# Attention slots of a fused kernel: the projection of the last query tile and the output projection's units placed in other slots

## The chip, the cores and the metric

The kernel runs on one core of a Trainium2 chip. The metric is the device time of that core in microseconds (us), as the median of several executions.

## The reference, cut to what matters

Eight items, each a sequence of 320 tokens (192 rows of a generated state-space kernel and 128 rows of text) by 512 features, pass through three stages: the state-space kernel generation, an attention layer and a feed-forward layer with ternary weights. The attention layer, which the change touches, is:

```
h = concatenate([h, txt], axis=1)                     # (8, 320, 512)
x = layernorm(h)
q = (x @ Wq.T), 32 heads of 16;  k, v = (x @ Wk.T), (x @ Wv.T), 8 heads of 16, each used by 4 query heads
weights = softmax(0.25 * q . k)
attn = weights . v                                    # (8, 320, 512)
h = h + attn @ Wo.T + bo
```

## The kernel before, in words

The attention stage (`attention_phase`) handles one of the 8 items (a batch b) after the other as a software pipeline, written out by hand for each engine. The work of a batch is cut into four **slots** p = 0 to 3, one for each pair of key heads, and a slot into ten **units**. Slot p of batch b holds work of several stages at once. In each unit TensorE (PE) first computes the "rows", two matmuls of 128 queries by 320 keys into the one PSUM tile `R`, for the slot two ahead (L812); VectorE (DVE) takes their maxima (`maximum`, L1100), which the softmax needs, and frees `R` for the next unit's rows. Then PE computes two transposed score tiles `ST` of the present slot (L833), whose exponentials ScalarE (ACT) takes (L1024). After these two, each unit has room for extra work, which a table in `step` of the PE program places. Its pieces are:

- `W(gp, ch)`: the exponentials times the values of the slot before, into `OA` (L849, L851). ACT copies the two results out (`copy_outputs`, L1009).
- `T(c)`: transposes of the next batch's x (L864), in slot 0. `V(i)`: the next batch's values (L889), in slot 1.
- `Q(n, c)`: a quarter of the projection of tile n for the next batch (L879). Tile 0 is the keys, tiles 1 to 4 are the queries. Four quarters accumulate in the PSUM tile `PJ`. After the fourth the result is split into three bf16 parts: ACT copies part 1 (`part1`, L995), DVE subtracts it from `PJ` (`rest1`, L1094) and so frees `PJ`, ACT rounds the rest (`part2`, L999), POOL subtracts again (`part3`, L1067). SyncE's queue (SP) then stores the three parts in DRAM (`store_parts`, L727) and loads them back in another layout as the stacked queries of the rows and scores (`load_queries`, L736).
- `O(s, c)`: a quarter of the output projection of the batch before for token tile s (96, 96 and 128 tokens, L902). It accumulates in the same `PJ`. After the fourth quarter DVE adds the residual (`add_residual`, L1124), which frees `PJ`.

So Q, O, T and V all use the one tile `PJ`, in the order of the program, and each waits until DVE or ACT has emptied it. In the same way `invert` (L1115) takes reciprocals of the softmax sums in units 6 to 9 of each slot on DVE, and `normalise` (L1072) multiplies on POOL. Each engine runs its list in program order, so a wait holds back everything behind it in that engine's list. The extra work of slots 2 and 3 before the change is, by unit:

```
slot 2: u0 Q(3,0)       u1 W W         u2 W Q(3,1)  u3 Q(3,2)         u4 Q(3,3)  u5 W W
        u6 W O(0,0)     u7 O(0,1)      u8 O(0,2)    u9 O(0,3)
slot 3: u0 Q(4,0)       u1 W W         u2 W Q(4,1)  u3 Q(4,2) Q(4,3)  u4 W W
        u5 W O(1,0) O(1,1)             u6 O(1,2) O(1,3)   u7 -   u8 O(2,0) O(2,1)   u9 O(2,2) O(2,3)
```

The batches run from b = -1 to 8. Slots 2 and 3 hold both Q and O in b = 1 to 6; b = -1 and 0 have no output projection yet, b = 7 and 8 no query projection any more. The functions that the diff touches:

## Time and profile before

| | us |
|---|---|
| median of three runs | 1165.39 |
| lowest and highest run | 1162.63, 1165.93 |
| the profiled execution's own time | 1162.09 |
| its span | 1159.8 |
| PE busy | 919.1 (79%) |
| DVE busy | 726.3 (63%) |
| ACT busy | 591.2 (51%) |

The attention stage lies between about 210 us and 875 us of the span. A busy time says how long an engine worked, not that it set the pace; for that one follows the starts of the unit's first matmuls, since each unit begins with the rows (L812).

### The profile page before, as it was taken

How to read it: one execution, taken by the hardware profiler on the slowest of the kernel's cores; microseconds unless marked ns; L12 is line 12 of the kernel's file. 1: busy time of each engine (PE TensorE's matmuls, PEld its weight loads, DVE VectorE, ACT ScalarE, POOL GpSimd, SP SyncE). 2: the span in 40 equal slices, each digit the busy share in tenths (PEclk: the TensorE clock that was granted, in tenths of full speed). 3: DMA queues.
4: the chain of work that ended last, by engine and by line, in shares of the span. 5: the costliest groups of instructions: out<-in, count | busy, mean ns of one | idle time of the engine just before them, and what ended most of it. 6: DMA issues, size and time to landing. Idle time of an engine off the chain costs nothing. (4 is left out here: it accounts for less than half of the span.)

```text
span 1159.8 us, 19722 instructions
## 1 busy us (share of the span) xinstructions
PE 919.1 (79%) x7038; PEld 472.3 (41%) x7068; DVE 726.3 (63%) x1225; ACT 591.2 (51%) x814; POOL 234.3 (20%) x247
## 2 busy tenths in 40 slices
PE   4029812557989999999999999997952699999996
PEld 3028712323444444454443444432311354545453
DVE  6975584245566566666666666666321788888883
ACT  4833336204555455455454554544502477777775
POOL 3189430000001010011010100100002224243420
PEclk9559956757989999999999999998876799999998
DMA  5380086222334434343333433423125011222211
GB/s 187 117 335 0 1 326 254 68 68 63 96 98 119 121 105 127 92 135 101 108 114 102 149 100 98 121 75 102 54 79 211 20 56 63 72 64 73 63 63 37
DMA packets 74365, 122.82 MB, mean 106 GB/s; under 512 B 7808, under 2 KB 41408, under 8 KB 73280
## 3 DMA queue, kind: packets, MB, share of 16 engines
q1 hardware_dynamic: 72176, 113.60, 31.0%
q0 software_dynamic: 2128, 8.39, 1.9%
q8 instruction: 41, 0.67, 0.3%
q14 instruction: 20, 0.16, 0.0%
HBM read 82.44 MB, written 39.19 MB: 105 GB/s over the span
## 5 line engine op out<-in xcount | busy, mean ns | idle before, releaser
L1100 DVE TENSOR_REDUCE attention_mx<-attention_R 128x2 f32<-128x640 f32 x320 | 263.6, 824 | 217.0 <-PE attention_R L812 215.0
L812 PE MATMUL attention_R<-attention_ks,attention_qs 96*128 96x320 bf16 x640 | 148.3, 315 | 50.8 <-DVE attention_mx L1100 33.1
L1024 ACT ACTIVATE attention_pr<-attention_ST 128x640 f32<-128x640 f32 x160 | 112.2, 703 | 136.3 <-PE attention_ST L833 135.6
L1024 ACT ACTIVATE room<-attention_ST 128x640 f32<-128x640 f32 x160 | 112.3, 703 | 113.5 <-PE attention_ST L833 111.2
L833 PE MATMUL attention_ST<-attention_qs,attention_ks 98*128 98x320 bf16 (+1 forms) x768 | 144.3, 309 | 0.6 <-ACT room L1024 0.6
L812 PEld LDWEIGHTS attention_R<-attention_ks,attention_qs 96*128 96x128 bf16 x640 | 47.7, 99 | 177.5 <-DVE attention_mx L1100 112.5
L1067 POOL TENSOR_TENSOR attention_qp<-attention_rr,attention_qp 128x320 bf16<-128x320 f32 x40 | 31.7, 791 | 391.1 <-ACT attention_qp L999 391.1
L902 PE MATMUL attention_PJ<-woT,attention_aT 128*96 128x512 f32 (+1 forms) x192 | 98.7, 628 | 13.7 <-POOL attention_aT L1072 10.4
L879 PE MATMUL attention_PJ<-room,wqT 128*128 128x320 f32 x256 | 94.1, 468 | 3.5 <-DVE attention_rr L1094 2.2
L1115 DVE RECIPROCAL room<-room 128x80 f32<-128x80 f32 x128 | 80.8, 639 | 9.8 <-DMA room<-outs_scratch 9.8
L1264 PE MATMUL ffn_PG<-gT,ffn_xqT 128*128 128x512 bf16 x302 | 81.4, 391 | 3.9 <-issue 1.2
L1264 PE MATMUL ffn_PU<-uT,ffn_xqT 128*128 128x512 bf16 x317 | 84.2, 387 | 0.3 <-issue 0.2
L1433 DVE SCALAR_TENSOR_TENSOR ffn_hid<-ffn_PU,ffn_sc,ffn_sg 128x512 f32<-128x512 f32 x80 | 59.9, 749 | 36.7 <-ACT ffn_sg L1357 35.2
L1312 PE MATMUL ffn_PD<-ffn_dT,ffn_hqT 128*128 128x512 bf16 x311 | 75.5, 386 | 5.3 <-ACT ffn_hqT L1344 4.8
L833 PEld LDWEIGHTS attention_ST<-attention_qs,attention_ks 98*128 98x128 bf16 (+1 forms) x768 | 59.1, 102 | 47.1 <-issue 16.0
L433 PE MATMUL ssm_pk<-ssm_facU,ssm_facL 128*64 128x64 f32 x384 | 29.5, 231 | 58.1 <-DVE ssm_facL L317 54.0
L1072 POOL TENSOR_TENSOR attention_aT<-attention_aT,room 128x320 f32<-128x320 f32 x32 | 27.5, 860 | 218.8 <-DVE room L1115 218.8
L1344 ACT COPY ffn_hqT<-ffn_PH 128x1024 bf16<-128x1024 bf16 x40 | 40.3, 1008 | 36.8 <-PE ffn_PH L1272 36.8
L1337 ACT ACTIVATE ffn_hid<-ffn_hid,cst,ffn_sc 128x1024 f32<-128x1024 f32 x40 | 49.4, 1234 | 17.0 <-DVE ffn_sc L1455 17.0
L1357 ACT ACTIVATE ffn_sg<-ffn_PG,ffn_sc 128x512 f32<-128x512 f32 x80 | 53.9, 675 | 7.7 <-PE ffn_PU L1264 7.7
L879 PEld LDWEIGHTS attention_PJ<-room,wqT 128*128 128x128 f32 x256 | 43.9, 198 | 29.2 <-issue 14.6
L902 PEld LDWEIGHTS attention_PJ<-woT,attention_aT 128*96 128x96 f32 (+1 forms) x192 | 29.8, 175 | 52.1 <-issue 33.2
(228 smaller groups left out, 1493.2 us busy)
## 6 DMA issues: line engine op xcount, KB each, us to landing
outs_scratch<-room SPq DMA_DIRECT2D x32, 320.0 KB, 5.0
parts_scratch<-attention_qp SPq DMA_DIRECT2D x40, 240.0 KB, 4.3
room<-in_L_ffn_w_down_dram SPq DMA_DIRECT2D x8, 1024.0 KB, 8.4
attention_qs<-parts_scratch SPq DMA_DIRECT2D x32, 240.0 KB
attention_qs<-parts_scratch SPq DMA_DIRECT2D x32, 160.0 KB
room<-outs_scratch SPq DMA_DIRECT2D x32, 160.0 KB
attention_aT<-outs_scratch SPq DMA_DIRECT2D x32, 160.0 KB
ffn_ha<-h_scratch SPq DMA_DIRECT2D x20, 256.0 KB, 3.5
```

The source lines that it names most:

```text
L812: ins = mm(R[:, k, 0:SEQ], qsf[p][0:KR, 128 * t:128 * t + 128], ks[par][0:KR, 2 * p + t // 10, :], start=True, stop=True)
L833: ins = mm(o, ks[par][:, g, c0:c0 + cn], qs[p][:, GRP * gp + 2 * u + h, :], start=True, stop=True)
L879: ins = mm(PJ[:, 0:SEQ], w, xT[:, c, :], start=(c == 0), stop=(c == 3))
L902: ins = mm(PJ[0:tn, :], aT[par][:, c, t0:t0 + tn], P["woT"][:, c, :], start=(c == 0), stop=(c == 3))
L1024: nc.scalar.activation(pr[p % 2][:, unit // 2, 2 * (unit % 2):2 * (unit % 2) + 2, :], ST[n % 2][:, :, 0:SEQ], ACT.Exp).then_inc(c_e.sem, 1)
L1100: nc.vector.reduce_max(mx[p % 2][:, 2 * i:2 * i + 2], R[:, :, 0:SEQ], axis=AX.X).then_inc(c_mr.sem, 1)
L1115: ins = nc.vector.reciprocal(part, part)
L1264: ins = mm(ps[n % 2][:], xqT[par][:, c, :], P[w][:, c, 512 * n:512 * n + 512], start=(c == 0), stop=(c == 3))
L1312: ins = mm(PD[:], hqT[par][:, k, :], dT[:, k, :], start=(k == 0), stop=(k == 15))
L1337: A(hid[par][:, h], hid[par][:, h], ACT.Identity, scale=sc[par][:, IH:IH + 1], bias=P["cst"][:, 0:1]).then_inc(c_ht1.sem, 1)
L1357: A(sg[n % 2][:], PG[n % 2][:], ACT.Silu, scale=sc[par][:, SXG:SXG + 1]).then_inc(c_si.sem, 1)
L1433: stn(hid[par][:, 512 * n:512 * n + 512], PU[n % 2][:], s(SXU), sg[n % 2][:], ALU.mult, ALU.mult).then_inc(c_mu.sem, 1)
```

## The change

Tile 4 of the queries, projected in slot 3 before, is projected in slot 2 behind tile 3. The first output tile O(0, .), whose four quarters lay in units 6 to 9 of slot 2, is put into units 8 and 9, two quarters in each. The other two output tiles are laid over units 3 to 9 of slot 3. The new table:

```
slot 2: u0 Q(3,0) Q(3,1)   u1 W W   u2 W Q(3,2)    u3 Q(3,3)        u4 W W   u5 Q(4,0) Q(4,1)
        u6 W Q(4,2)        u7 Q(4,3)               u8 O(0,0) O(0,1)          u9 O(0,2) O(0,3)
slot 3: u0 -               u1 W W   u2 W           u3 O(1,0) O(1,1) u4 W W   u5 O(1,2) O(1,3)
        u6 W               u7 O(2,0) O(2,1)        u8 -                      u9 O(2,2) O(2,3)
```

With it go ACT's two casts and DVE's `rest1` of tile 4 (ACT in units 7 and 8, DVE in unit 8, of slot 2), POOL's `part3` of tile 4 (slot 2, ahead of `normalise`), SP's store of its parts (slot 2, between the store of the outputs and `load_x`), and DVE's residual of the second output tile (from unit 7 to unit 6 of slot 3). The first output tile now waits until all five `rest1` of the batch are done; before, it waited for four of them and the second output tile for the fifth.

```
@@ -778,7 +778,7 @@
                             load_shifts(b1, p1)
                         if has(k3):
                             load_queries(b3, p3)
-                        if p and has(1):
+                        if p in (1, 2) and has(1):
                             store_parts(b + 1, p + 1)
                         if p == 0 and has(1):
                             store_parts(b + 1, 0)
@@ -789,6 +789,8 @@
                             store_parts(b + 1, 1)
                         if p == 0 and has(-1):
                             load_residual(b - 1)
+                        if p == 2 and has(1):
+                            store_parts(b + 1, 4)
                         if p == 2 and has(2):
                             load_x(b + 2)
                     if has(-1):
@@ -873,8 +875,6 @@
                             wait(pe, c_r1, c_r1.this(b, n))
                         if n == 3:
                             wait(pe, c_v, c_v.this(b))
-                        if n == 4 and has_before:
-                            wait(pe, c_h1, c_h1.this(b - 2, 1))
                     w = P["wqT"][:, c, 128 * (n - 1):128 * n] if n else P["wkT"][:, c, :]
                     ins = mm(PJ[:, 0:SEQ], w, xT[:, c, :], start=(c == 0), stop=(c == 3))
                     if c == 3:
@@ -897,8 +897,8 @@
                             wait(pe, c_an, c_an.this(b))
                         else:
                             wait(pe, c_h1, c_h1.this(b, s))
-                        if has_after and s < 2:
-                            wait(pe, c_r1, c_r1.this(b + 2, 4 + s))
+                        if has_after and s == 0:
+                            wait(pe, c_r1, c_r1.this(b + 2))
                     ins = mm(PJ[0:tn, :], aT[par][:, c, t0:t0 + tn], P["woT"][:, c, :], start=(c == 0), stop=(c == 3))
                     if c == 3:
                         ins.then_inc(c_wo.sem, 1)
@@ -940,39 +940,56 @@
                                     Q(1, 0), Q(1, 1)
                                 elif unit == 8:
                                     Q(1, 2), Q(1, 3)
-                            elif p < 3:
+                            elif p == 1:
                                 if unit == 0:
-                                    Q(p + 1, 0)
+                                    Q(2, 0)
                                 elif unit == 1:
                                     W(0, 0), W(0, 1)
                                 elif unit == 2:
-                                    W(0, 2), Q(p + 1, 1)
+                                    W(0, 2), Q(2, 1)
                                 elif unit == 3:
-                                    Q(p + 1, 2)
+                                    Q(2, 2)
                                 elif unit == 4:
-                                    Q(p + 1, 3)
+                                    Q(2, 3)
                                 elif unit == 5:
                                     W(1, 0), W(1, 1)
                                 elif unit == 6:
                                     W(1, 2)
                                 if unit >= 6:
-                                    V(unit - 6) if p == 1 else O(0, unit - 6)
-                            else:
+                                    V(unit - 6)
+                            elif p == 2:
                                 if unit == 0:
-                                    Q(4, 0)
+                                    Q(3, 0), Q(3, 1)
                                 elif unit == 1:
                                     W(0, 0), W(0, 1)
                                 elif unit == 2:
-                                    W(0, 2), Q(4, 1)
+                                    W(0, 2), Q(3, 2)
                                 elif unit == 3:
-                                    Q(4, 2), Q(4, 3)
+                                    Q(3, 3)
                                 elif unit == 4:
                                     W(1, 0), W(1, 1)
                                 elif unit == 5:
-                                    W(1, 2), O(1, 0), O(1, 1)
+                                    Q(4, 0), Q(4, 1)
                                 elif unit == 6:
+                                    W(1, 2), Q(4, 2)
+                                elif unit == 7:
+                                    Q(4, 3)
+                                else:
+                                    O(0, 2 * unit - 16), O(0, 2 * unit - 15)
+                            else:
+                                if unit == 1:
+                                    W(0, 0), W(0, 1)
+                                elif unit == 2:
+                                    W(0, 2)
+                                elif unit == 3:
+                                    O(1, 0), O(1, 1)
+                                elif unit == 4:
+                                    W(1, 0), W(1, 1)
+                                elif unit == 5:
                                     O(1, 2), O(1, 3)
-                                elif unit == 8:
+                                elif unit == 6:
+                                    W(1, 2)
+                                elif unit == 7:
                                     O(2, 0), O(2, 1)
                                 elif unit == 9:
                                     O(2, 2), O(2, 3)
@@ -1036,25 +1053,34 @@
                                     A1(1)
                                 elif unit == 9:
                                     A2(1)
-                            elif p < 3:
+                            elif p == 1:
                                 if unit == 2:
                                     O(0)
                                 elif unit == 4:
-                                    A1(p + 1)
+                                    A1(2)
                                 elif unit == 5:
-                                    A2(p + 1)
+                                    A2(2)
                                 elif unit == 6:
                                     O(1)
-                                elif unit == 9 and p == 1 and has(1):
+                                elif unit == 9 and has(1):
                                     values(b + 1, 1 - par)
+                            elif p == 2:
+                                if unit == 2:
+                                    O(0)
+                                elif unit == 3:
+                                    A1(3)
+                                elif unit == 4:
+                                    A2(3)
+                                elif unit == 6:
+                                    O(1)
+                                elif unit == 7:
+                                    A1(4)
+                                elif unit == 8:
+                                    A2(4)
                             else:
                                 if unit == 2:
                                     O(0)
-                                elif unit == 3:
-                                    A1(4)
-                                elif unit == 4:
-                                    A2(4)
-                                elif unit == 5:
+                                elif unit == 6:
                                     O(1)
                 batches(act, step)
 
@@ -1074,10 +1100,10 @@
                 def step(b, par, has):
                     for p in range(NP):
                         bo, paro, po, ko = group(b, par, p, -2)
-                        if has(1):
+                        if p < 3 and has(1):
                             part3(b + 1, p + 1 if p else 0)
-                        if p == 0 and has(1):
-                            part3(b + 1, 1)
+                        if p in (0, 2) and has(1):
+                            part3(b + 1, 2 * p if p else 1)
                         if has(ko):
                             normalise(bo, paro, po)
                 batches(pool, step)
@@ -1133,13 +1159,15 @@
                                 maximum(br, pr_, unit)
                             if unit == 0 and has(km):
                                 shifts(bm, pm)
-                            if has(1) and (p, unit) in ((0, 6), (1, 5), (2, 5), (3, 4)):
-                                rest1(b + 1, (0, 2, 3, 4)[p])
+                            if has(1) and (p, unit) in ((0, 6), (1, 5), (2, 4)):
+                                rest1(b + 1, (0, 2, 3)[p])
+                            if p == 2 and unit == 8 and has(1):
+                                rest1(b + 1, 4)
                             if unit >= 6 and has(ko):
                                 invert(bo, po, unit - 6)
                             if p == 0 and unit == 9 and has(1):
                                 rest1(b + 1, 1)
-                            if p == 3 and unit == 7 and has(-1):
+                            if p == 3 and unit == 6 and has(-1):
                                 add_residual(b - 1, 1)
                         if p >= 2 and has(-1):
                             add_residual(b - 1, 2 * p - 4)
```

What this does to the order of instructions, on PE first, near the end of slot 2 (units 7 to 9 before). `R` is the rows' tile, `ST` the scores', `PJ` the shared tile; L902 is O, L879 is Q. Before:

```order
L812 MATMUL attention_R<-attention_ks,attention_qs 128x320 x2
L833 MATMUL attention_ST<-attention_qs,attention_ks 128x320 x2
L902 MATMUL attention_PJ<-woT,attention_aT 96x512
L679 REGISTER_ALU
L812 MATMUL attention_R<-attention_ks,attention_qs 128x320 x2
L833 MATMUL attention_ST<-attention_qs,attention_ks 64x320 x4
L902 MATMUL attention_PJ<-woT,attention_aT 96x512
```

and in the changed kernel (L814, L835, L902 are the same three kinds), units 7 and 8:

```order
L814 MATMUL attention_R<-attention_ks,attention_qs 128x320 x2
L835 MATMUL attention_ST<-attention_qs,attention_ks 128x320 x2
L879 MATMUL attention_PJ<-room,wqT 128x320
L814 MATMUL attention_R<-attention_ks,attention_qs 128x320 x2
L835 MATMUL attention_ST<-attention_qs,attention_ks 64x320 x4
L902 MATMUL attention_PJ<-woT,attention_aT 96x512 x2
```

The last quarter of tile 4 now stands one unit ahead of the first two quarters of the output tile, with only that unit's rows and scores between them.

On DVE, the end of slot 2 and the start of slot 3 before (L1100 maxima, L1115 reciprocals, L1124 residual):

```order
L1100 TENSOR_REDUCE attention_mx<-attention_R 128x2
L1115 RECIPROCAL room<-room 128x80
L1100 TENSOR_REDUCE attention_mx<-attention_R 128x2
L1115 RECIPROCAL room<-room 128x80
L1124 TENSOR_TENSOR attention_ho<-attention_PJ,attention_ho 96x512
```

and in the changed kernel (L1126, L1141, L1150 are the same three, L1120 is `rest1`):

```order
L1126 TENSOR_REDUCE attention_mx<-attention_R 128x2
L1120 TENSOR_TENSOR attention_rr<-attention_PJ,attention_qp 128x320
L1141 RECIPROCAL room<-room 128x80
L1126 TENSOR_REDUCE attention_mx<-attention_R 128x2
L1141 RECIPROCAL room<-room 128x80
L1150 TENSOR_TENSOR attention_ho<-attention_PJ,attention_ho 96x512
```

`rest1` of tile 4 stands behind the maxima of unit 8, whose rows PE issues in the same unit as the two output quarters that wait for it.

In slot 3 of the changed kernel, DVE from unit 6 on:

```order
L1126 TENSOR_REDUCE attention_mx<-attention_R 128x2 x6
L1141 RECIPROCAL room<-room 128x80
L1150 TENSOR_TENSOR attention_ho<-attention_PJ,attention_ho 96x512
L1126 TENSOR_REDUCE attention_mx<-attention_R 128x2
L1141 RECIPROCAL room<-room 128x80
```

The residual of the second output tile follows the first reciprocal, one unit earlier than before, ahead of the maxima of unit 7, and the third output tile now waits for it in unit 7 instead of unit 8.

## Rows read from the trace of the kernel before

**Rows 1.** Waits between 300 and 850 us: who waited, for whom, us, times, longest.

```profile
PEld attention_R L812 <- DVE attention_mx L1100: 86.7, 147, 1.2
```

**Rows 2.** Windows: slot 2 of batch 3, slot 0 of batches 4 and 1; busy us, PEclk.

```profile
522.55:539.46 16.91, 16.70 (x110) 6.78 (x110) 11.26 (x17) 8.65 (x14) 0.90 (x2) 1.00 0.43 120
560.61:578.55 17.94, 16.87 (x123) 8.37 (x122) 11.45 (x18) 10.48 (x19) 1.00 (x2) 1.00 0.39 122
335.69:355.66 19.97, 19.26 (x122) 9.51 (x122) 11.44 (x18) 10.90 (x20) 1.65 (x2) 0.85 0.25 77
```

The columns are the window, its length, then busy us (instructions) of PE, PE's weight loads, DVE, ACT and POOL, the granted clock of PE as a share of full speed, DMA share and GB/s.

**Rows 3.** Timeline of PE in slot 2 of batch 3: start us, duration, what.

```profile
522.55 0.44 PE L812 MATMUL attention_R<-attention_ks,attention_qs 96*128 96x320 bf16 x2 [0.99 <-DMA attention_qs<-parts_scratch]
...
523.21 0.70 PE L879 MATMUL attention_PJ<-room,wqT 128*128 128x320 f32 x2
523.91 0.45 PE L812 MATMUL attention_R<-attention_ks,attention_qs 96*128 96x320 bf16 x2
...
529.10 0.45 PE L812 MATMUL attention_R<-attention_ks,attention_qs 96*128 96x320 bf16 x2
...
532.33 0.45 PE L812 MATMUL attention_R<-attention_ks,attention_qs 96*128 96x320 bf16 x2
...
533.65 1.10 PE L902 MATMUL attention_PJ<-woT,attention_aT 128*96 128x512 f32 x2
534.59 0.44 PE L812 MATMUL attention_R<-attention_ks,attention_qs 96*128 96x320 bf16 x2
...
535.99 0.43 PE L812 MATMUL attention_R<-attention_ks,attention_qs 96*128 96x320 bf16 x2
...
539.46 0.44 PE L812 MATMUL attention_R<-attention_ks,attention_qs 96*128 96x320 bf16 x2
```

**Rows 4.** Timeline of PE in slot 3 of batch 3.

```profile
541.06 0.45 PE L812 MATMUL attention_R<-attention_ks,attention_qs 96*128 96x320 bf16 x2
...
542.92 0.45 PE L812 MATMUL attention_R<-attention_ks,attention_qs 96*128 96x320 bf16 x2
...
544.89 0.44 PE L812 MATMUL attention_R<-attention_ks,attention_qs 96*128 96x320 bf16 x2
...
546.51 0.44 PE L812 MATMUL attention_R<-attention_ks,attention_qs 96*128 96x320 bf16 x2
...
548.37 0.44 PE L812 MATMUL attention_R<-attention_ks,attention_qs 96*128 96x320 bf16 x2
...
551.49 0.44 PE L812 MATMUL attention_R<-attention_ks,attention_qs 96*128 96x320 bf16 x2
...
553.75 0.44 PE L812 MATMUL attention_R<-attention_ks,attention_qs 96*128 96x320 bf16 x2
...
555.11 0.45 PE L812 MATMUL attention_R<-attention_ks,attention_qs 96*128 96x320 bf16 x2 [0.65 <-DVE attention_mx L1100]
...
556.20 1.98 PE L902 MATMUL attention_PJ<-woT,attention_aT 128*128 128x512 f32 x4 [0.26 <-DVE attention_ho L1124]
558.02 0.44 PE L812 MATMUL attention_R<-attention_ks,attention_qs 96*128 96x320 bf16 x2
...
560.61 0.44 PE L812 MATMUL attention_R<-attention_ks,attention_qs 96*128 96x320 bf16 x2
```

**Rows 5.** Timeline of DVE: `rest1` in slot 2, then unit 7 of slot 3.

```profile
531.69 0.48 DVE L1094 TENSOR_TENSOR attention_rr<-attention_PJ,attention_qp 128x320 f32<-128x320 f32 x1
...
554.22 0.82 DVE L1100 TENSOR_REDUCE attention_mx<-attention_R 128x2 f32<-128x640 f32 x1 [0.88 <-PE attention_R L812]
554.97 0.64 DVE L1115 RECIPROCAL room<-room 128x80 f32<-128x80 f32 x1
555.52 0.62 DVE L1124 TENSOR_TENSOR attention_ho<-attention_PJ,attention_ho 96x512 f32<-96x512 f32 x1
```

**Rows 6.** Timeline of SP: loads of stacked queries, issued in slots 1 and 3.

```profile
511.51 1.93 SPq L736 DMA_DIRECT2D attention_qs<-parts_scratch  x3
...
544.00 1.91 SPq L736 DMA_DIRECT2D attention_qs<-parts_scratch  x3
```

## The prediction

> **What bounds the kernel now.** I read the waits first, since only attention is touched. There PE's first matmuls of a unit, the rows, wait for DVE's maxima 147 times and 86.7 us in all [rows 1]. That is the floor of a unit: the rows' tile is single, so rows, maxima and the next rows follow each other. A unit with nothing extra runs from 553.75 to 555.11, 1.36 us, 0.65 of them PE's idling [rows 4]. The windows show the rest: in slot 2 PE is busy 16.70 of 16.91 us at full clock [rows 2]. So a unit lasts as long as the longer of the floor of 1.36 and PE's own work, and work put into one unit can't use the idle time of another. The timelines of PE, read from one start of L812 to the next, give the price of each filling [rows 3, 4]:
>
> - one Q: 522.55 to 523.91, 1.36; the floor.
> - two Q (slot 3, unit 3): 544.89 to 546.51, 1.62.
> - W W (unit 4): 546.51 to 548.37, 1.86.
> - W Q (unit 2): 542.92 to 544.89, 1.97.
> - W O (slot 2, unit 6): 532.33 to 534.59, 2.26. O begins at 533.65, so rows, scores and W are through after 1.32 and a unit with one W is at the floor too.
> - one O (unit 7): 534.59 to 535.99, 1.40.
> - two O (slot 3, unit 6): 551.49 to 553.75, 2.26.
> - W O O (unit 5): 548.37 to 551.49, 3.12.
> - units 8 and 9 with one O each: 535.99 to 539.46, 3.47 together.
> - two O of 128 tokens in unit 9: 558.02 to 560.61, 2.59.
>
> **The change, part by part, for one full batch.** PE's work is the same before and after; only its placing and its waits differ.
>
> Slot 2. Unit 0 gets a second Q. The pair alone costs 1.62, and the transposition of the maxima in this unit adds something: the first Q begins 0.66 after the rows [rows 3]. Rows and scores alone take PE 0.54 (two O last 0.86 more than one, and 1.40 - 0.86 = 0.54), so a Q takes half of 1.62 - 0.54, 0.54 as well. 0.66 and two Q give 1.74, between 1.62 and 2.06 (0.66 and twice the 0.70 that the row gives): +0.38. Units 4 and 5 were Q and W W, 529.10 to 532.33, 3.23 [rows 3]; they become W W and two Q, 1.86 + 1.62 = 3.48: +0.25. Unit 6 goes from 2.26 to W Q, 1.97: -0.29. Unit 7 goes from 1.40 to 1.36: -0.04. Units 1, 2 and 3 stay.
>
> Unit 8 is the heart. Its two O need the shared tile, so they wait until DVE has subtracted tile 4 from it. DVE does that behind the maxima of unit 8. These start 0.47 after the rows (553.75 to 554.22) and hold DVE 0.75 (to 554.97) [rows 4, 5]; `rest1` lasts 0.48 [rows 5]; PE follows a DVE result after 0.06 (555.52 + 0.62 to 556.20) [rows 4, 5]. O begins 1.76 after the rows. PE would be ready after about 0.76, as 2.59 less the 1.82 that two O take (556.20 to 558.02) shows [rows 4]. So there is **a new wait of 1.0 us**, and nothing else is ahead of the O in PE's list to fill it: the rows of unit 9 stand behind. With 1.80 for the two O (1.72, from 2.26 less 0.54, is the low end; 1.88, twice the 0.94 from 533.65 to 534.59, the high one) unit 8 lasts 3.56 and unit 9 2.59, together 6.15 in place of 3.47: +2.68. Slot 2 sums to **+2.98**.
>
> Slot 3. Unit 0 loses a Q, but DVE's residual and maxima set its 1.60 (539.46 to 541.06), above the floor [rows 3, 4]: 0, at most -0.24. Unit 2: 1.97 to 1.36, -0.61. Unit 3: 1.62 to two O, 2.26, +0.64. Unit 5: 3.12 to 2.26, -0.86. Unit 6: 2.26 to one W, 1.36, -0.90. Unit 7: empty before, two O now. They wait for the second residual, which DVE does in unit 6: 0.47 + 0.75 + 0.55 (554.97 to 555.52) + 0.62 + 0.06 = 2.45 after the rows of unit 6, 1.09 after those of unit 7 [rows 5]; with 1.82 for the pair unit 7 lasts 2.91, +1.55. Unit 8 is empty now: 555.11 to 558.02 was 2.91 [rows 4], it becomes 1.36, -1.55. Units 1, 4 and 9 stay. Slot 3 sums to **-1.73**: what is won is the idle time of the old unit 7 and the pressed units 5 and 6.
>
> Net: +1.25 us in a full batch, six of them (b = 1 to 6): +7.5. In b = 0, with Q but no O, the same prices give in slot 2 +0.38 + 0.25 + 0.61 (W to W Q) and in slot 3 -0.61 - 0.26, together +0.4. In b = -1 no scores run and units are at the floor, in b = 7 and 8 no rows run at the end and the PE work is only reordered: 0, within half a us. **Sum +7.9.**
>
> What is costed at nothing. ACT's casts of tile 4 lie beside exponentials; ACT is busy 8.65 of 16.91 us in slot 2 [rows 2]. POOL is busy 0.90 there, so `part3` ahead of `normalise` finds it free. SP waits for the parts of tile 4 near the end of slot 2, and behind it stand `load_x`, whose data are needed a whole slot later, and slot 3's loads. The queries loaded in slot 3 are the tightest: issued at 544.00, 4.5 into the slot [rows 3, 6], needed at its end. A load issued at 511.51 let the rows start at 522.55 after a wait of 0.99, so it takes about 11.0 [rows 3, 6]. A slot 3 of 21.15 - 1.73 = 19.4 leaves 14.9. If this cover of 3.9 went, it would be a wait at the start of slot 0. The wait of 0.99 at the start of slot 2 hangs on slots 0 and 1, which are not changed; it stays.
>
> A rule speaks against the new wait more than the sum does. The trace shows full clock in slot 2 of batch 3, which begins behind a wait of 0.99 [rows 2, 3], and in slot 0 of batch 4, but a mean of 0.85 in slot 0 of batch 1, which follows a slot with little extra work, and there the slot lasts 19.97 instead of 17.94 [rows 2]. The Trainium skill ("TensorE: Matmul & The Clock Gate", section "HAM oscillation — how this bites in real kernels") says that idle gaps of PE inside a loop can drop its clock to half, anew in every round. [...] The row after 0.99 of waiting shows none, so the sum has no such term; it is a rival.
>
> The profiled execution took 1162.09, and +7.9 makes 1170.0. It lies 3.3 below the median 1165.39, so for the median I say **1173.3**. With the low ends (1.62, 1.72, unit 0 of slot 3 shorter) the net is about +0.7 a batch, +5; with the high ends about +1.6, +10.
>
> **The rivals.**
>
> - The wait isn't there: tile 4 is off the shared tile before PE needs it. Then 6 x 1.0 falls away, 7.9 - 6.0 = +1.9, 1167.3: no change. For it speaks that ACT has cast the tile by then; against it, that DVE's list puts `rest1` behind the maxima of the same unit. It decides if O starts under 0.9 after the rows of unit 8.
> - Faster: slot 2 is set by its transfers, not by PE. It begins with a wait for queries [rows 3], and a load of 11 us issued some 5 into a slot of 16.9 just fits. If the end of slot 2 hung on it, the added work would vanish in waiting and slot 3's -1.73 x 6 = -10.4 would stand alone: 1155.0. It decides where less than 1.1 of slot 2's +2.98 shows. Against it: 16.70 of 16.91 busy, and slot 3 starts at 539.46 with no wait [rows 2, 3].
> - The clock falls once in each full batch at the new wait, at the price of the rows: 19.97 - 17.94 = 2.03, times 6 = 12.2 on top, 1185.5. It decides if the granted clock in slots 2 and 3 leaves 1.00. [...]
>
> **How the numbers follow.** Forecast 0.76, no wait 0.12, faster 0.05, clock 0.07. About 0.3%, 3.5 us, is what a measurement here can tell from nothing. The forecast's own range is 1170 to 1176, and the runs scatter by about 1.7 to each side. The range reaches down to the rival without the wait and leaves out the other two: 1166.5 to 1178. Slower: forecast and clock, less a little at the forecast's low end, 0.82; within 0.3%: 0.13; faster: 0.05.
>
> **What would show it.** In a full batch slot 2 should last 19.9 instead of 16.9 and slot 3 19.4 instead of 21.15, so the batch is 1.2 to 1.3 longer. PE's first O in unit 8 of slot 2 should show a wait of about 1.0 for DVE's `rest1` (L1120), the first O in unit 7 of slot 3 one of about 0.5 for the residual. No wait at the start of slots 3 and 0 for queries, and clock 1.00 throughout. It is wrong if slot 2 grows by less than 2, if the pair of O begins without a wait, or if slot 3 shrinks by clearly more than 2.

## The result and the profile after

The changed kernel is slower, as forecast: a median of 1171.34 us over five runs (1168.08 to 1175.45) against 1165.24 for the kernel before in the same comparison. The ratio estimated from these runs is 1.0082, with a 95% interval of 1.0058 to 1.0106. The two medians alone give 6.1 us (1.0052) and the two means 7.5 us (1.0064), both below the estimate, so the loss is clear and its size is known only to within some us: 6 to 10, about 0.5 to 0.8%. Its profiled execution took 1168.08 us (span 1165.8), 5.99 more than the profiled one of before (1162.09).

Two windows of the kernel after, slots 2 and 3 of batch 3 (columns as in [rows 2]):

```profile
523.07:542.91 19.84, 18.71 (x118) 8.49 (x119) 11.73 (x19) 9.80 (x17) 3.06 (x4) 1.00 0.33 102
542.91:562.44 19.53, 17.77 (x110) 7.14 (x109) 11.97 (x18) 7.88 (x12) 0.88 (x2) 1.00 0.26 78
```

Slot 2 lasts 19.84 us where it lasted 16.91 [rows 2], slot 3 lasts 19.53 where it lasted 21.15 [rows 3, 4]. The clock is full in both. In slot 2 PE's idle time has grown from 0.21 us to 1.13, though it has more to do. The timeline of PE shows where (L814 opens a unit, as L812 did; L902 is O; "..." marks rows left out):

```profile
523.07 0.44 PE L814 MATMUL attention_R<-attention_ks,attention_qs 96*128 96x320 bf16 x2
...
524.81 0.44 PE L814 MATMUL attention_R<-attention_ks,attention_qs 96*128 96x320 bf16 x2
...
529.99 0.44 PE L814 MATMUL attention_R<-attention_ks,attention_qs 96*128 96x320 bf16 x2
...
533.49 0.44 PE L814 MATMUL attention_R<-attention_ks,attention_qs 96*128 96x320 bf16 x2
...
535.44 0.44 PE L814 MATMUL attention_R<-attention_ks,attention_qs 96*128 96x320 bf16 x2
...
536.80 0.45 PE L814 MATMUL attention_R<-attention_ks,attention_qs 96*128 96x320 bf16 x2
...
538.56 1.96 PE L902 MATMUL attention_PJ<-woT,attention_aT 128*96 128x512 f32 x4 [0.92 <-DVE attention_rr L1120]
540.35 0.44 PE L814 MATMUL attention_R<-attention_ks,attention_qs 96*128 96x320 bf16 x2
...
542.91 0.44 PE L814 MATMUL attention_R<-attention_ks,attention_qs 96*128 96x320 bf16 x2
```

In unit 8, which opens at 536.80, the first O starts at 538.56, 1.76 after the rows, behind an idle time of 0.92 that DVE's subtraction ended. O begins where the prediction put it, to the hundredth (1.76). DVE at that moment (L1126 maxima, L1120 the subtraction `rest1`):

```profile
537.28 0.82 DVE L1126 TENSOR_REDUCE attention_mx<-attention_R 128x2 f32<-128x640 f32 x1
538.02 0.48 DVE L1120 TENSOR_TENSOR attention_rr<-attention_PJ,attention_qp 128x320 f32<-128x320 f32 x1
```

The waits between 300 and 860 us list it six times, once in each full batch; none such stood in the kernel before (columns as in [rows 1]):

```profile
PE attention_PJ L902 <- DVE attention_rr L1120: 5.7, 6, 1.0
PE attention_R L814 <- DMA attention_qs<-parts_scratch: 5.0, 6, 2.0
```

The same list of the kernel before has the waits for the queries, and for the shared tile only short ones behind residuals:

```profile
PE attention_R L812 <- DMA attention_qs<-parts_scratch: 6.1, 6, 1.7
PE attention_PJ L902 <- DVE attention_ho L1124: 1.6, 6, 0.3
```

Slot 3 of the kernel after, where units 2 and 6 are at the floor and unit 7 waits for the residual:

```profile
544.58 0.45 PE L814 MATMUL attention_R<-attention_ks,attention_qs 96*128 96x320 bf16 x2 [0.86 <-DVE attention_mx L1126]
...
546.45 0.44 PE L814 MATMUL attention_R<-attention_ks,attention_qs 96*128 96x320 bf16 x2
...
547.82 0.45 PE L814 MATMUL attention_R<-attention_ks,attention_qs 96*128 96x320 bf16 x2
...
554.22 0.44 PE L814 MATMUL attention_R<-attention_ks,attention_qs 96*128 96x320 bf16 x2
...
555.58 0.45 PE L814 MATMUL attention_R<-attention_ks,attention_qs 96*128 96x320 bf16 x2
...
556.67 1.98 PE L902 MATMUL attention_PJ<-woT,attention_aT 128*128 128x512 f32 x4 [0.38 <-DVE attention_ho L1150]
558.50 0.44 PE L814 MATMUL attention_R<-attention_ks,attention_qs 96*128 96x320 bf16 x2
```

The unit that was empty and lasted 1.36, unit 7, now holds the two O and lasts 555.58 to 558.50, 2.92.

### The profile page after: what moved, and what is told of

It is laid out like the page before. It is cut to its first block and busy times, and to the rows that moved or that the text cites. A ratio compares the mean times of both kernels' runs of the same rounds, so it can differ in the third digit from the quotient of the medians.

```text
span 1165.8 us, 19748 instructions
## 1 busy us (share of the span) xinstructions
PE 914.1 (78%) x7068; PEld 470.9 (40%) x7068; DVE 726.2 (62%) x1225; ACT 590.1 (51%) x814; POOL 234.1 (20%) x247
## 5 line engine op out<-in xcount | busy, mean ns | idle before, releaser
L1126 DVE TENSOR_REDUCE attention_mx<-attention_R 128x2 f32<-128x640 f32 x320 | 263.3, 823 | 222.2 <-PE attention_R L814 219.8
L814 PE MATMUL attention_R<-attention_ks,attention_qs 96*128 96x320 bf16 x640 | 147.2, 313 | 59.3 <-DVE attention_mx L1126 40.8
L835 PE MATMUL attention_ST<-attention_qs,attention_ks 98*128 98x320 bf16 (+1 forms) x768 | 143.7, 308 | 0.1
L814 PEld LDWEIGHTS attention_R<-attention_ks,attention_qs 96*128 96x128 bf16 x640 | 47.5, 99 | 181.3 <-DVE attention_mx L1126 112.0
L902 PE MATMUL attention_PJ<-woT,attention_aT 128*96 128x512 f32 (+1 forms) x192 | 95.1, 621 | 20.0 <-POOL attention_aT L1098 10.4
L879 PE MATMUL attention_PJ<-room,wqT 128*128 128x320 f32 x256 | 89.0, 452 | 2.5 <-DVE attention_rr L1120 2.2
L1292 PE MATMUL ffn_PG<-gT,ffn_xqT 128*128 128x512 bf16 x320 | 85.8, 392 | 1.9 <-DVE ffn_dT L1450 1.1
L1141 DVE RECIPROCAL room<-room 128x80 f32<-128x80 f32 x128 | 80.8, 638 | 10.4 <-DMA room<-outs_scratch 10.4
L1340 PE MATMUL ffn_PD<-ffn_dT,ffn_hqT 128*128 128x512 bf16 x320 | 79.0, 392 | 4.8 <-ACT ffn_hqT L1372 4.8
L835 PEld LDWEIGHTS attention_ST<-attention_qs,attention_ks 98*128 98x128 bf16 (+1 forms) x768 | 59.3, 102 | 45.0 <-issue 15.4
L902 PEld LDWEIGHTS attention_PJ<-woT,attention_aT 128*96 128x96 f32 (+1 forms) x192 | 30.9, 176 | 58.7 <-issue 34.5
L879 PEld LDWEIGHTS attention_PJ<-room,wqT 128*128 128x128 f32 x256 | 42.9, 191 | 27.2 <-issue 13.2
```

Source lines behind the costliest of these rows:

```text
L814: ins = mm(R[:, k, 0:SEQ], qsf[p][0:KR, 128 * t:128 * t + 128], ks[par][0:KR, 2 * p + t // 10, :], start=True, stop=True)
L835: ins = mm(o, ks[par][:, g, c0:c0 + cn], qs[p][:, GRP * gp + 2 * u + h, :], start=True, stop=True)
L879: ins = mm(PJ[:, 0:SEQ], w, xT[:, c, :], start=(c == 0), stop=(c == 3))
L902: ins = mm(PJ[0:tn, :], aT[par][:, c, t0:t0 + tn], P["woT"][:, c, :], start=(c == 0), stop=(c == 3))
L1126: nc.vector.reduce_max(mx[p % 2][:, 2 * i:2 * i + 2], R[:, :, 0:SEQ], axis=AX.X).then_inc(c_mr.sem, 1)
L1141: ins = nc.vector.reciprocal(part, part)
```

## The experiments

All five new kernels keep the work of the kernel they start from; only places in the lists of DVE, PE and ACT differ. Ratios are to the kernel before, measured beside each. "..." marks lines left out of an edit.

**Half of the wait taken away.** On DVE the subtraction of tile 4 goes ahead of the maxima of unit 8:

```
                         for unit in range(10):
+                            if p == 2 and unit == 8 and has(1):
+                                rest1(b + 1, 4)
                             if has(kr):
                                 maximum(br, pr_, unit)
...
-                            if p == 2 and unit == 8 and has(1):
-                                rest1(b + 1, 4)
```

> The changed kernel with the subtraction of tile 4 ahead of the maxima of unit 8 in slot 2 instead of behind them. Theory (the new wait of the output quarters lies on the path): the subtraction can start when the last reciprocal ends, about 0.48 us after the rows of unit 8, and last 0.48; the output quarters start about 1.0 after the rows instead of 1.76, so 0.76 is won in each of six batches, 4.6 us: about 1.0039 less than the changed kernel, near 1166.8 us where that gives 1171.3, or 1.001 to 1.002 of the kernel before. The maxima of unit 8 come 0.4 later, which hurts nothing, since the next rows are behind the two output quarters. Rival (the wait is hidden elsewhere, the cost is only the fuller units): no change against the changed kernel.

Measured: 1.0023 (1.0003 to 1.0043), median 1169.12. Unit 8 of slot 2, timelines of PE and DVE:

```profile
607.06 0.45 PE L814 MATMUL attention_R<-attention_ks,attention_qs 96*128 96x320 bf16 x2
...
608.05 1.96 PE L902 MATMUL attention_PJ<-woT,attention_aT 128*96 128x512 f32 x4 [0.15 <-DVE attention_rr L1120]
609.84 0.44 PE L814 MATMUL attention_R<-attention_ks,attention_qs 96*128 96x320 bf16 x2
```

```profile
607.50 0.49 DVE L1120 TENSOR_TENSOR attention_rr<-attention_PJ,attention_qp 128x320 f32<-128x320 f32 x1
```

O starts 0.99 after the rows, with an idle time of 0.15, and the unit lasts 2.78 instead of 3.55. From the transposition of the maxima that opens slot 2 to that of slot 3 it is 19.06 to 19.26 us in the six full batches, where it is 19.83 to 19.90 in the changed kernel: 0.6 to 0.8 less. The ratio fell by 0.6 points (1.0082 to 1.0023; 4.6 us would be 0.4), and the two intervals don't meet. The wait is on the path; a hidden wait would have left the ratio alone.

**The wait lengthened.** The same two lines moved the other way, behind the reciprocal:

```
-                            if p == 2 and unit == 8 and has(1):
-                                rest1(b + 1, 4)
                             if unit >= 6 and has(ko):
                                 invert(bo, po, unit - 6)
+                            if p == 2 and unit == 8 and has(1):
+                                rest1(b + 1, 4)
```

> The changed kernel with the subtraction of tile 4 behind the reciprocal of unit 8 as well: the wait is lengthened by one reciprocal. Theory: the output quarters start 2.3 us after the rows of unit 8 instead of 1.76, +0.56 in each of six batches, +3.4 us on the changed kernel (1174.7 where that gives 1171.3), at unchanged clock. Rival (a longer wait of PE lets its clock fall): the granted clock in slots 2 and 3 below 1.00 and over 2 us more per full batch, 15 us in all. Rival (the wait is hidden): no change.

Measured: 1.0100 (1.0077 to 1.0124), median 1177.83. Against a forecast sum of 7.9 + 3.4 = 11.3 us, that is 0.97%, it fits, though the interval meets that of the changed kernel (1.0058 to 1.0106), so the times alone don't show the step. The trace does: slot 2 lasts 20.34 to 20.52 in five of the six full batches, about 0.5 more than in the changed kernel. But in one batch something else happens. PE in slot 2 of batch 4:

```profile
622.87 0.45 PE L814 MATMUL attention_R<-attention_ks,attention_qs 96*128 96x320 bf16 x2
...
625.14 3.36 PE L902 MATMUL attention_PJ<-woT,attention_aT 128*96 128x512 f32 x4 [1.43 <-DVE attention_rr L1120]
628.29 0.74 PE L814 MATMUL attention_R<-attention_ks,attention_qs 96*128 96x320 bf16 x2
```

```profile
625.14:628.29 3.15, 3.15 (x5) 0.94 (x5) 0.00 (x0) 0.43 (x1) 0.79 (x1) 0.57 0.33 88
```

After an idle time of 1.43 the two O take 3.15 instead of about 1.8, at a mean granted clock of 0.57: mostly the lower level, 1.2 GHz. The slot lasts 22.00, about 1.6 us more than its neighbours. The Trainium skill ("TensorE: Matmul & The Clock Gate", section "HAM oscillation — how this bites in real kernels") describes a kernel in which PE waits in every round for a transfer, longer than it works, and its clock falls in every round. The waits here are shorter than the work around them, and the fall came in one of six. An idle time of this length doesn't settle it either: the six waits for the subtraction were 1.43 (four times) and 1.52 (twice), and the longer ones were followed by none. The fall came behind the wait; that the wait brought it on is not shown.

**Slot 2's part of the change alone.** The O of slot 3, and the second residual, keep their old places:

```
-                                elif unit == 3:
-                                    O(1, 0), O(1, 1)
                                 elif unit == 4:
                                     W(1, 0), W(1, 1)
                                 elif unit == 5:
-                                    O(1, 2), O(1, 3)
+                                    W(1, 2), O(1, 0), O(1, 1)
                                 elif unit == 6:
-                                    W(1, 2)
-                                elif unit == 7:
+                                    O(1, 2), O(1, 3)
+                                elif unit == 8:
                                     O(2, 0), O(2, 1)
...
-                                elif unit == 6:
+                                elif unit == 5:
                                     O(1)
...
-                            if p == 3 and unit == 6 and has(-1):
+                            if p == 3 and unit == 7 and has(-1):
```

> The changed kernel with the output quarters of slot 3 as in the kernel before (W O O in unit 5, O O in unit 6, unit 7 empty, O O in units 8 and 9): the change to slot 2 alone. Theory (each unit costs the longer of 1.36 us and its PE work): slot 3 lasts 21.15 - 0.61 - 0.26 = 20.3 us instead of 19.5, +0.8 per full batch, +4.6 on the changed kernel: 1176, 1.011 to 1.012 of the kernel before. Rival (the spreading in slot 3 brings nothing, since work is only reordered): no change against the changed kernel.

Measured: 1.0117 (1.0091 to 1.0143), median 1180.74. In the trace slot 2 keeps its idle time of 0.92 and its 19.84, and slot 3 runs 625.83 to 646.20:

```profile
625.83 0.44 PE L814 MATMUL attention_R<-attention_ks,attention_qs 96*128 96x320 bf16 x2
...
646.20 0.44 PE L814 MATMUL attention_R<-attention_ks,attention_qs 96*128 96x320 bf16 x2
```

That is 20.37, 0.84 more than in the changed kernel, against the 0.87 of the forecast: the spreading in slot 3 does win what the unit prices say, and reordering the same work does change the time. The slot's length is the evidence here; the interval of the ratio meets that of the changed kernel.

**Slot 3 alone made even, in the kernel before.** Tile 4 stays in slot 3:

```
                                 elif unit == 5:
-                                    W(1, 2), O(1, 0), O(1, 1)
+                                    W(1, 2), O(1, 0)
                                 elif unit == 6:
-                                    O(1, 2), O(1, 3)
+                                    O(1, 1), O(1, 2)
+                                elif unit == 7:
+                                    O(1, 3)
...
+                            if p == 3 and unit == 7 and has(-1):
+                                add_residual(b - 1, 1)
                             if unit >= 6 and has(ko):
                                 invert(bo, po, unit - 6)
...
-                            if p == 3 and unit == 7 and has(-1):
-                                add_residual(b - 1, 1)
```

> The kernel before with slot 3 alone made even: W O in unit 5, O O in unit 6, one O in unit 7, the residual of the second output tile ahead of the reciprocal of unit 7; tile 4 stays in slot 3 and the first output tile in slot 2. Theory: unit 5 goes from 3.12 to 2.26, unit 6 stays at 2.26, unit 7 from 1.36 to 1.40, and unit 8 from 2.91 to 2.58, since the residual is done before PE needs the tile: -1.15 in each of six batches, -6.9 us on the kernel before, 0.994 of it, near 1158. Rival (slot 2's transfers or the queries' loads bound the batch): the gain reappears as waits for queries at the start of slot 0 and the time stays within 0.2% of the kernel before.

Measured: 0.9930 (0.9906 to 0.9954), median 1156.80. This version beats both kernels. Its PE in slot 3:

```profile
550.30 0.44 PE L812 MATMUL attention_R<-attention_ks,attention_qs 96*128 96x320 bf16 x2
...
550.85 1.02 PE L902 MATMUL attention_PJ<-woT,attention_aT 128*96 128x512 f32 x2
551.71 0.44 PE L812 MATMUL attention_R<-attention_ks,attention_qs 96*128 96x320 bf16 x2
...
552.65 1.98 PE L902 MATMUL attention_PJ<-woT,attention_aT 128*128 128x512 f32 x4
554.47 0.44 PE L812 MATMUL attention_R<-attention_ks,attention_qs 96*128 96x320 bf16 x2
```

Unit 7 carries one O in 1.41, the time that an empty unit takes anyway, and unit 8 lasts 2.76 instead of 2.91. Slot 3 lasts 20.26 instead of about 21.2. The gain of 0.9 in a full batch is less than the 1.15 expected. The residual still ends 0.18 too late for unit 8: on DVE it no longer waits for the reciprocal, but it can start only when unit 7's O is through. The ratio reaches what was expected all the same, within its interval. No wait for queries took the gain's place at the start of slot 0. The edit moves the O and the residual together; which of the two wins how much is read from the units, not from runs of their own.

**Both waits shortened in the changed kernel.** To the first experiment this adds, on DVE:

```
+                            if p == 3 and unit == 6 and has(-1):
+                                add_residual(b - 1, 1)
                             if unit >= 6 and has(ko):
                                 invert(bo, po, unit - 6)
...
-                            if p == 3 and unit == 6 and has(-1):
-                                add_residual(b - 1, 1)
```

> The changed kernel with both waits of the output quarters shortened by order on DVE alone: the subtraction of tile 4 ahead of the maxima of unit 8 in slot 2, and the residual of the second output tile ahead of the reciprocal of unit 6 in slot 3. The tables of PE, ACT, POOL and SP stay those of the change. Theory (the placing is neutral by itself, the loss is the waits): -0.76 in slot 2 and, since the residual then ends about 1.9 us after the rows of unit 6, just when PE is ready, -0.5 in slot 3, 1.3 in each of six batches: 7.5 us less than the changed kernel, equal to the kernel before within 0.2% (ratio 0.999 to 1.001). Rival (the loss lies in the fuller slot 2, whatever the waits): no better than the kernel with the first of the two, 1.0023 of the kernel before.

Measured: 1.0000 (0.9982 to 1.0019), median 1163.00 beside 1163.26 for the kernel before. PE in units 6 and 7 of slot 3:

```profile
552.82 0.44 PE L814 MATMUL attention_R<-attention_ks,attention_qs 96*128 96x320 bf16 x2
...
554.18 0.45 PE L814 MATMUL attention_R<-attention_ks,attention_qs 96*128 96x320 bf16 x2
...
554.77 1.99 PE L902 MATMUL attention_PJ<-woT,attention_aT 128*128 128x512 f32 x4
556.59 0.44 PE L814 MATMUL attention_R<-attention_ks,attention_qs 96*128 96x320 bf16 x2
```

O follows the scores without a wait, unit 7 lasts 2.41 instead of 2.92. Slots 2 and 3 of batch 3, from transposition to transposition, in this kernel and then in the kernel before:

```profile
523.00:542.06 19.06, 18.70 (x119) 8.47 (x117) 11.95 (x19) 9.33 (x16) 2.79 (x4) 1.00 0.35 104
542.06:561.08 19.02, 17.64 (x111) 7.14 (x109) 11.96 (x19) 7.89 (x12) 0.86 (x1) 1.00 0.27 80
```

```profile
523.10:540.01 16.91, 16.70 (x111) 6.79 (x109) 11.70 (x18) 8.65 (x14) 1.18 (x2) 1.00 0.43 121
540.01:561.15 21.14, 20.19 (x119) 8.55 (x117) 12.31 (x20) 8.77 (x14) 2.12 (x3) 1.00 0.23 69
```

The pair takes 38.08 here and 38.05 before. Against the first experiment's kernel slot 3 is 0.51 shorter (19.02 for 19.53); the two ratios alone, whose intervals meet, would not show that step. With the tables of the change untouched and only two places in DVE's list moved, the loss is gone, to within the interval of 0.2% each way. So the loss is the waits; the placing of the change as a whole is worth nothing either way.

**Two kernels looked at again.** No edit: the changed kernel and that of the first experiment, for what differs between executions.

> The changed kernel once more, for its trace. Theory: the full batches (slots 2 and 3) take the same time as in the first trace within 0.1 us, and what differs between executions is the granted clock in the first and last batch of the attention stage, where no output or no query projection fills PE. Rival: the full batches themselves differ.

> The kernel with the subtraction of tile 4 ahead of the maxima of unit 8 once more, for its trace: its executions spread from 1160.8 to 1172.2 us, and the fast ones had the higher mean clock. Theory: slot 2 lasts 19.1 and slot 3 19.5 us in every full batch as in the first trace, and a slower execution has its extra time at a granted clock of 0.5 in the first batch or in the last two. Rival: waits for queries at the start of slot 2 make the difference.

The changed kernel took 1173.57 this time, 5.5 more than in its first trace. Its slots 2 and 3 last the same as in the first trace, 19.83 and 19.53 in most full batches and within 0.14 in all of them. Windows over slot 3 of batch 0, first in the first trace, then in the second:

```profile
320.53:336.00 15.47, 12.16 (x96) 4.46 (x94) 11.19 (x17) 7.88 (x12) 1.25 (x2) 0.91 0.45 134
```

```profile
322.19:339.62 17.43, 14.20 (x94) 4.87 (x93) 10.96 (x17) 7.89 (x12) 0.90 (x2) 0.79 0.43 122
```

The slot takes 2.0 more, and the one after it 19.88 instead of 19.11; together 2.7 of the 5.5 us. Another 1.6 lie in a full batch, so the rival is true in part. Slot 0 of batch 3 takes 19.24 instead of 17.62, at a mean clock of 0.91, and it begins behind an idle time of 1.13:

```profile
493.33 0.44 PE L814 MATMUL attention_R<-attention_ks,attention_qs 96*128 96x320 bf16 x2 [1.13 <-issue]
```

```profile
493.89:513.13 19.24, 18.28 (x124) 8.98 (x121) 11.33 (x18) 10.59 (x19) 0.79 (x1) 0.91 0.42 125
```

The first trace has a gap of 1.02 at this place and a full clock behind it. The other kernel took 1166.71 (first trace 1160.84). Measured between the transpositions, its slot 2 lasts 19.06 and slot 3 19.53 in both traces (batches 3 and 4), but slot 3 of batch 0, here by windows of the first and of the second trace, does not agree:

```profile
319.40:334.20 14.80, 11.16 (x94) 4.27 (x95) 10.90 (x17) 7.90 (x13) 0.86 (x1) 1.00 0.48 140
```

```profile
322.20:339.40 17.20, 13.97 (x95) 4.89 (x94) 10.89 (x16) 7.89 (x12) 0.86 (x1) 0.80 0.42 123
```

The same 94 or 95 matmul records take 14.8 at full clock and 17.2 at 0.80, and the slot after it 17.6 and 19.7. Both together make 4.5 of the 5.9 us by which the two executions differ. The waits for queries aren't the difference: the six slots 1 of the full batches, at whose end PE waits for the queries of slot 2, take 105.7 and 105.9 in all.

## Why the prediction was right, point by point

- **Unit prices and their sum.** Slot 2 was forecast to grow by 2.98 and grew by 2.93 (16.91 to 19.84). Slot 3 was forecast to shrink by 1.73 and shrank by 1.62 (21.15 to 19.53). Unit 0 of slot 2 is 1.74 as said, unit 8 is 3.55 against 3.56, unit 7 of slot 3 is 2.92 against 2.91. The largest difference in a unit is slot 3's unit 0, which lasts 1.67 against 1.60: 542.91 to 544.58. All the other units of both slots are within 0.04 of what the prediction gives them, so the premise, that a unit lasts as long as the longer of its floor and PE's own work, holds.
- **The new wait.** Forecast as 1.0 us lost in unit 8; the row shows O 1.76 after the rows and 0.92 of it idle, since PE was ready after 0.84 and not 0.76. The one for the residual in unit 7 of slot 3 was forecast as about 0.5, with O 1.09 after the rows; it is 0.38, with O at 1.09. Shortening the first moved the slot and the time as forecast; lengthening it moved the slot as forecast.
- **What was costed at nothing.** The queries loaded in the shorter slot 3 are in time: slot 0 starts at 562.44 with no wait. The waits for queries were left at their old size; they are 6.1 us in all in the kernel before, and 5.0 and 6.2 in the two traces of the changed one, so they scatter by a us of themselves. Two terms costed at nothing were not nothing, the turn of the loop and batch -1; they stand in the last point.
- **Two readings of the prediction.** The 86.7 us in 147 waits are those of PE's weight loads for the rows; the rows' matmuls themselves have 19.4 us in 40 waits in the same list. The floor of 1.36 was read from the timeline and doesn't hang on it. The low end of the range, by the three terms that it names, is +0.8 a batch rather than 0.7, which is the same +5.
- **The rivals.** The wait isn't hidden (first experiment). Slot 2 doesn't absorb its work in transfers, since the batch grew by what slots 2 and 3 say. The clock stays at 1.00 in slots 2 and 3 of the full batches in both traces of the changed kernel, so no fall came with the new wait. The section of the Trainium skill that the prediction names is about waits for transfers longer than PE's own work; it does not say that a wait of 1.0 us costs a fall, so it gives this rival no support. The forecast of a clock of 1.00 throughout did fail once, in slot 0 of batch 3 of the second trace.
- **The part that was off.** From the transposition at the start of slot 0 of batch 1 to that of batch 7:

```profile
336.73 0.42 PE L819 MATMUL attention_OA<-ident,attention_mx 128*20 128x128 f32 x1
...
781.84 0.27 PE L819 MATMUL attention_OA<-ident,attention_mx 128*20 128x128 f32 x1
```

in the kernel before, and in the changed one

```profile
336.00 0.42 PE L821 MATMUL attention_OA<-ident,attention_mx 128*20 128x128 f32 x1
...
788.12 0.27 PE L821 MATMUL attention_OA<-ident,attention_mx 128*20 128x128 f32 x1
```

That is 445.11 and 452.12, +7.0 for the six full batches against the forecast +7.5. The agreement is closer than the parts are. Slot 2 makes +17.9, which is six times 2.98. Slot 3 makes -9.3 instead of -10.4, and slots 0 and 1, which the change doesn't touch, -1.6. Most of what slot 3 lacks lies in batch 2, at the turn of the loop over batches, where PE in the changed kernel stands idle for 1.02 and in the kernel before for 0.22:

```profile
488.15 0.44 PE L814 MATMUL attention_R<-attention_ks,attention_qs 96*128 96x320 bf16 x2 [1.02 <-issue]
```

```profile
486.79 0.44 PE L812 MATMUL attention_R<-attention_ks,attention_qs 96*128 96x320 bf16 x2 [0.22 <-issue]
```

In the second trace of the changed kernel the same stretch takes 456.2, +11.1, with the fall of the clock in batch 3 and longer waits for queries in it. So +7.0 is in part luck. The profiled executions differ by 6.0 rather than 7.9, since the changed one reached this point 0.7 earlier and spent 0.3 less behind it. The interval of the ratio, 6.8 to 12.4 us, holds the 7.9, as the ratios of the five variants hold what was expected of them.

The step that was too simple is batch 0. It was priced at +0.4 by unit prices that hold at full clock. By the transpositions its slots 2 and 3 last 31.45 in the kernel before and 31.43 in the one with slot 3 alone made even. In the seven traces with tile 4 moved to slot 2 they last 31.78, 32.41, 34.59, 34.67 (twice), 34.73 and 38.77. The shortest of these is at full clock, and is +0.3, about what the unit prices give, though the kernel before is at 0.94 in its slot 3. The others have a mean clock of 0.91, 0.80 and 0.79 in slot 3, and in the longest, a trace of the lengthened wait, 0.50 all through:

```profile
321.96:343.70 21.74, 19.73 (x94) 5.81 (x93) 11.14 (x17) 7.88 (x12) 1.18 (x2) 0.50 0.35 105
```

So moving tile 4 goes with about 3 us more there in four of seven executions and 7 in one, where the forecast had 0.4. Moving it out of slot 3 leaves PE little to do there, as no output projection runs yet (busy 11.16 of 14.80 us at full clock); that this is why the clock falls more often is only argued, as no experiment changed batch 0 alone. Batch -1, costed at nothing within half a us, gave something back: its slot 2 lasts 18.15 in the two traces with the old order and 16.69 to 16.96 in the seven others.

## What to carry to other kernels

When several engines run hand-ordered lists over one shared buffer, price each step by the longer of its fixed cycle and its own work, and then look at each place where the buffer changes hands: which instruction frees it, and what stands ahead of that one in its own engine's list. Here the same amount of work in fuller steps cost nothing, and two handovers placed one instruction too late cost the whole 0.5 to 0.8%. Work pays when it is put into steps that idle anyway (unit 7), one quarter at a time, with the releasing instruction moved ahead of work that nobody is waiting for.

## What the runs showed of the hardware that had not been expected

In the full batches of the nine traces PE stood idle for 1.1 us or more nineteen times, up to 1.52. Two of these were followed by a fall of the granted clock, the one of 1.43 in the lengthened wait and the one of 1.13 in the second trace of the changed kernel, each at a price of 1.6 us; the longer ones, of 1.50 and 1.52, were not, nor was any shorter one, among them eighteen waits of 0.92 to 1.01 for the subtraction. So in this kernel the length of a single idle time doesn't say whether the clock will fall.

In the thin first batch the same 94 or 95 matmul records took 14.8 us at full clock and 17.2 at 0.80 from one execution to the next. Over the twelve executions of the first experiment's kernel the mean clock and the time go together: 1160.84 us at 0.907, 1161.71 at 0.910, 1172.01 at 0.896, 1172.16 at 0.898.

The loop over batches turns once, between batches 2 and 3, and PE waits there for nothing that the profile shows. The two traces with the old places of O in slot 3 have 0.22 and no such gap; the seven with other places have 0.92 (slot 3 alone made even) and 1.01 to 1.50. It goes with the list of slot 3; its cause stays open.
